# Pieces of the weight sums in a retention and BitNet layer: a new count for each step and unit

### Which function is being tuned?

```python
# x: (4, 4096, 2048) f32; attention weights 2048 x 2048, gate and up 8192 x 2048, down 2048 x 8192
scale = 1.0 / clip(mean(abs(w)), EPS)                    # one number for a whole weight
wq = clip(round(w * scale), -1.0, 1.0) / scale           # w_gate, w_up, w_down become ternary

x = x + ln(retention(ln(x), wq, wk, wv, wg, wo, ln_w, ln_b))   # 16 heads, decaying causal scores
x = x + ln(ffn(ln(x), w_gate, w_up, w_down))             # needs the three scales
```

### Which lines change?

The pieces keep their order and their engines; how many go to each place changes.

| place | before | after |
|---|---|---|
| prefix passes 1 and 2, steps 0 to 5 | 3 each | 1 each |
| prefix passes 1 and 2, steps 6 to 15 | 3 each | 4 each |
| units u with u % 4 = 3 or 0, each of 4 chunks | 4, 3, 4, 3 | 2, 2, 2, 2 |
| units u with u % 4 = 1 or 2, each of 4 chunks | 4, 3, 4, 3 | 5, 5, 5, 5 |
| gate blocks, all together | 64 | 68 |

```diff
-    SUM_PRE = 3
-    SUM_U0 = 2 * NT * SUM_PRE
+    SUM_STEP = [1 if t < 6 else 4 for t in range(NT)]
+    SUM_U0 = 2 * sum(SUM_STEP)
+    SUM_CH = (2, 5, 5, 2)
+
+    def sums_of_step(g, t):
+        k = (g - 1) * sum(SUM_STEP) + sum(SUM_STEP[:t])
+        return range(k, k + SUM_STEP[t])
 
     def sums_of_chunk(u, c):
 
-        k = (u - 1) * 14 + (0, 4, 7, 11)[c]
-        return range(SUM_U0 + k, SUM_U0 + k + (4, 3, 4, 3)[c])
+        k = SUM_U0 + 4 * sum(SUM_CH[v % 4] for v in range(1, u)) + c * SUM_CH[u % 4]
+        return range(k, k + SUM_CH[u % 4])
...
                     if g in (1, 2):
-                        k = ((g - 1) * NT + t) * SUM_PRE
-                        sums(range(k, k + SUM_PRE))
+                        sums(sums_of_step(g, t))
```

### Where does the old version spend its time?

The page is one execution under the profiler, slowest core; times in us unless marked ns, Lnnn a source line. Parts: engine busy times, 40 slices in busy tenths (PEclk is TensorE's granted clock), DMA queues, the critical chain, the costliest instruction groups (busy, mean ns, idle before and its releaser), DMA issues.

```text
span 5375.9 us, 60757 instructions; the slowest of 8 cores (5338.3 to 5375.9 us)
## 1 busy us (share of the span) xinstructions
PE 4517.5 (84%) x21931; PEld 2107.1 (39%) x22290; DVE 2477.5 (46%) x2775; ACT 1432.5 (27%) x2145; POOL 377.1 (7%) x605
## 2 busy tenths in 40 slices
PE   5888898898889455569898898868999989999995
PEld 2444444444444232223333343433444434444442
DVE  3323433443422466535568538773344653437411
ACT  1222233333333243446563344001111001110000
POOL 0000000000011000001222222000000000000000
PEclk8999999998999677789999899989999999999997
DMA  6586447757689333289996687333222232222342
GB/s 141 153 218 193 122 135 179 187 174 183 180 210 242 123 125 114 98 281 327 331 330 210 195 235 224 114 61 114 75 75 91 69 118 83 75 75 75 85 137 86
DMA packets 180292, 838.67 MB, mean 156 GB/s; under 512 B 23072, under 2 KB 23072, under 8 KB 158752
## 3 DMA queue, kind: packets, MB, share of 16 engines
q1 hardware_dynamic: 122544, 572.58, 34.1%
q0 software_dynamic: 57456, 262.20, 18.0%
HBM read 784.34 MB, written 109.07 MB: 166 GB/s over the span
## 4 chain that ended last, share of the span: by engine, by line
PE 57%; DMA 26%; DVE 11%; issue 3%; ACT 2%; POOL 0%; DVEq 0%; POOLq 0%; SPq 0%; ACTq 0%
PE PA L1409 15%; PE PA L1612 10%; PE PA L1606 10%; DMA tgu_s<-ring 9%; PE PA L1637 7%; DMA mst<-wgu 5%; PE PA L1560 4%; PE PB L1637 4%; DMA mst<-wd 3%; DVE ot L1006 2%; PE PT L1637 2%; PE PS L1637 2%; DMA out<-x2h 2%; DVE cols L734 1%; DMA xt<-x_own 1%
## 5 line engine op out<-in xcount | busy, mean ns | idle before, releaser
L1606 PE MATMUL PA<-xq,ring 128*128 128x512 bf16 x4012 | 925.7, 381 | 85.4 <-DVE ring L1089 75.3
L1409 PE MATMUL PA<-slab,X 128*128 128x512 bf16 x3989 | 925.8, 388 | 43.0 <-ACT kp L1173 23.0
L1612 PE MATMUL PA<-xq,ring 128*128 128x512 bf16 x4014 | 940.6, 385 | 5.1 <-issue 1.0
L1606 PEld LDWEIGHTS PA<-xq,ring 128*128 128x128 fp8e4 x4096 | 400.6, 98 | 573.2 <-issue 99.8
L1409 PEld LDWEIGHTS PA<-slab,X 128*128 128x128 bf16 x4096 | 403.4, 100 | 515.2 <-issue 83.6
L1612 PEld LDWEIGHTS PA<-xq,ring 128*128 128x128 fp8e4 x4096 | 405.7, 99 | 492.9 <-issue 30.3
L1637 PE MATMUL PA<-ring,reg 128*128 128x512 fp8e4 x2048 | 457.6, 387 | 28.2 <-DMA ring<-td_s 26.0
L1409 PE MATMUL PA<-X,slab 128*128 128x512 bf16 x1995 | 454.7, 382 | 3.0 <-issue 0.2
L768 DVE TENSOR_REDUCE acols<-mst 128x1 f32<-128x1024 f32 x192 | 230.7, 1213 | 417.3 <-DMA mst<-wgu 213.6
L1352 ACT ACTIVATE sg<-sg 128x512 f32<-128x512 f32 x256 | 160.7, 628 | 978.9 <-DVE sg L1115 978.6
L1115 DVE TENSOR_TENSOR sg<-PA,SBG 128x512 f32<-128x512 f32 x256 | 176.3, 689 | 395.4 <-PE PA L1606 385.9
(11 more groups left out here) (174 smaller groups left out, 4051.9 us busy)
## 6 DMA issues: line engine op xcount, KB each, us to landing
mst<-wgu SPq DMA_DIRECT2D x256, 512.0 KB, 5.5
stg<-wgu SPq DMA_DIRECT2D x64, 2048.0 KB, 23.6
ring<-tgu_s SPq DMA_DIRECT2D x192, 512.0 KB, 3.2
mst<-wd SPq DMA_DIRECT2D x128, 512.0 KB, 6.1
tds<-wd POOLq DMA_DIRECT2D x128, 512.0 KB, 6.3
ring<-td_s SPq DMA_DIRECT2D x128, 512.0 KB, 3.2
xt<-x_own SPq DMA_DIRECT2D x32, 1024.0 KB, 5.1
tgu_s<-ring POOLq DMA_DIRECT2D x64, 512.0 KB, 15.4
```

The costliest lines, as they stand in the source:

```text
L1409: m = pe.matmul(out=bank[b % 3], lhsT=lhsT, rhs=rhs, start=(k == 0), stop=(k == FC - 1), skip_group_check=True)
L1606: m = pe.matmul(out=psg, lhsT=wt[:, k * 128:(k + 1) * 128], rhs=xs[:, k * G:(k + 1) * G], start=(k == 0), stop=(k == FC - 1), skip_group_c ...
L1612: m = pe.matmul(out=psu, lhsT=wt[:, D + k * 128:D + (k + 1) * 128], rhs=xs[:, k * G:(k + 1) * G], start=(k == 0), stop=(k == FC - 1), skip ...
```

### How fast was the old version?

| | before |
|---|---|
| times of three runs | 5385.79, 5390.85, 5889.6 us |
| profiled execution, its own time | 5377.6 us |
| its span, slowest core (2) | 5375.9 us |
| PE busy | 4517.5 us, 84% |
| VectorE, ScalarE busy | 2477.5 us, 1432.5 us |
| TensorE idle in 800-900, 1000-1100, 1200-1300, 1400-1500 us | 22.5, 21.9, 23.4, 18.9 us |
| TensorE idle in 700-800, 900-1000, 1100-1200, 1300-1400 us | 0.6 us each |
| last sum instruction of a piece | 1743.6 us |

### What was predicted before the run?

Bound by TensorE while the DMA engines keep up, by DMA where a slab load falls among the loads of the weight sums. Terms -60, +16, -8 and +9 give -43 us: 5348 us, range 5315 to 5388.

### Faster or slower?

The edit cost 1.1% of the run time.

The change made the kernel slower: 5445.48 and 5451.78 us, where the kernel before took 5385.79 to 5390.85 us. The ratio is 1.0113, with a 95% interval of 1.0084 to 1.0142. That is about 60 us more, under 2%.

The account below looks back on a forecast made before the run.

Parts of the forecast that it names:

- 15 us at each of four such boundaries: Units around a slab boundary: moving 12 of 28 pieces away returns about 15 of 22.5 us lost at each, -60 us.
- 4 us more per pair: Units between boundaries: rate rises from 172 to about 235 GB/s, a fifth piece per chunk waits for a buffer, +16 us.
- gain 8 us by making room for the slabs: Prefix passes: fewer pieces in the first six steps free slab loads, later steps fill beyond 215 GB/s, -8 us in all.
- four more pieces in the gate blocks: Gate blocks, taken as DMA bound at 0.92 and 236 GB/s: 2.1 MB more to load, +9 us.
- the other side: Middle units and late prefix steps saturate DMA, ScalarE stalls some 12 us per unit, end at 5440 us; no separate chance.

### Why was the prediction wrong?

I forecast 43 us less, and the kernel took about 60 us more. The kernel first runs prefix passes of 16 steps, then 16 units of four chunks of attention each, and beside them VectorE and ScalarE sum up the weights in pieces of 0.5 MB. The main cause: these pieces go through three buffers, and a buffer is loaded again only after its piece is summed. The change put five pieces in a row at the end of each chunk in two units of every four, and four pieces into each of the last ten steps of two prefix passes. VectorE and ScalarE then stand for the round trip of a load, 5 us or more, again and again, and what TensorE needs stands behind the sums in their programs. With seven buffers from the first unit on and nothing else changed, the units took 738.0 us instead of 886.6 us, and the whole kernel 5280 to 5290 us instead of 5445 us. With eight buffers in the prefix passes alone, the two passes took 228.2 us instead of 294.2 us.

- I said that the program is bound by DMA in the two units around which slabs of attention weights load, and that fewer pieces there would give back 15 us at each of four such boundaries. Nearly right in size: the two units went from 64.7 and 55.3 us to 50.1 and 57.9 us, -12 us each time, -48 us in all. All of it came in the first of the two. Half of the reason held: with the old even counts and seven buffers the first took 45.9 us, so three buffers had been its limit, and the second took 61.1 us at a DMA share of 0.91.
- I said that the two units between, with 20 pieces instead of 14, would take 4 us more per pair. This step failed. They took +9.6 and +12.1 us, 87 us over four pairs where I had 16. I had compared the new rate, about 235 GB/s, with what DMA reaches elsewhere, and charged only a little for the fifth piece of a chunk that waits for a buffer. DMA stood at 0.54 to 0.60 while the two engines stood 81 us before their sums in two units. The row of five was nearly all of it: with two pieces placed early in the chunk and three at its end, on the same three buffers and counts, the units took 47.5 and 47.1 us instead of 54.9 and 58.0 us (45.3 and 45.9 us before).
- I said that the prefix passes would gain 8 us by making room for the slabs, a term for which I gave no sum. Its sign was wrong: they lost 15.6 and 20.6 us. I took 215 GB/s as today's limit. With eight buffers the same steps moved 292 GB/s and each pass took 114.1 us, so neither DMA nor the slab load was the limit, but three buffers at four pieces per step. The bunched pieces also met the slab load that they were meant to avoid: at the end of a pass VectorE stood 17 us for one piece.
- I said that four more pieces in the gate blocks would cost 9 us. About right: the stretch from the end of the last unit to the last sum grew by 6.2 us. That this stretch is bound by DMA at 236 GB/s was not right: with seven buffers it moved 258 GB/s instead of 240 (medians over the cores) and took 180 us instead of 202.
- For the other side I had named stalls of some 12 us per unit and an end at 5440 us, with saturated DMA as the reason. The size is what happened: the middle units grew by 9.6 and 12.1 us, the kernel came to 5445 us. The reason was not the cause: with seven buffers the same counts ran in those units at 185 and 237 GB/s with TensorE busy throughout.

The Trainium skill, page "Perfetto Trace Analysis", section "Identifying Performance Opportunities", says that the same gap repeating on the engine that should be saturated can mean that there is no room in SBUF for the next tile. The trace agrees: in the two units of five pieces per chunk TensorE stood nine times, up to 3.7 us, for what VectorE or ScalarE writes behind the sums, 17.7 us in all, and not once with four more buffers.

Shown by experiments: the split of the loss between the two parts (VectorE's last sum came 34 us later with the new counts in the units alone, 41 us later with those in the prefix alone, 73 us later with both), and the three buffers as its cause in both. Not tested: the even counts with eight buffers in the prefix, so what the new counts alone are worth there stays open. Not traced: the 16 us by which the part behind the output projection was shorter.

### What carries over to other kernels?

When work that rides along is moved to quiet stretches, count the pieces that stand in a row at one place of an engine's program and compare them with the buffers that they go through in turn, their ring; a rate per unit that DMA could carry says nothing about that. One piece more than buffers can still be harmless: four and three by turns on three buffers left TensorE idle for 0.7 us in two units, five for 17.6 us, and four in every prefix step of 7.1 us made most of those steps 7.3 to 10 us long. If a row is too long, spread it over places some microseconds apart, or deepen the ring with tiles that are idle in that phase, and only then shift the load. The order matters: in the units the same new counts cost 36 to 41 us with three buffers and rows of five, gained 62 us with three buffers and the rows split, and gained 54 us against the old counts when both had seven buffers.

### What did the runs show of the hardware?

- In the prefix passes, stretches at a DMA share of 0.81 to 0.84 and 215 to 239 GB/s looked full and were not: with more loads in flight the same kind of stretch moved 292 GB/s at 0.94, TensorE busy throughout at a granted clock of 1.00.
- A piece's load takes a median of 5.2 us in the prefix steps without a slab load. Issued by SyncE 0.5 us after GpSimd had issued a slab load, one took 20.4 us, and VectorE stood 17 us for it. The Trainium skill, page "DMA: Bandwidth & Descriptors", section "Issuing engines are not separate DMA queues", says that transfers started by different engines run on the same 16 DMA engines and interleave; the trace agrees with its 20.4 us.
- With seven buffers and even counts, the unit in which the last slabs load still took 61.1 us instead of 46, at 235 GB/s and a share of 0.91, with one wait of 17.7 us for a piece. The loads of pieces under way there took up to 32 us to land, so the slab loads hold the pieces up longer than four more buffers cover.
